# The last block's second MLP layer, norm, turning and logits, taken token tile by token tile

## What was changed

The four tiles of the last block get a unit of work each, with a PSUM bank for each tile's second layer, two banks in turn for the turned rows and one for the logits. ScalarE takes a square root of one column for each tile; VectorE takes a reciprocal and a normalisation for each tile, in the order sum 0, norm 0, sum 1, sum 2, norm 1, sum 3, norm 2, norm 3. The ten products on zeros between the second layer and the turning are gone. The store of the sum waits for the four new sums, and the DMA queue on SyncE waits for one more stored chunk in the first step. The table of bank turns loses the units of the last block that no longer use it. `run_steps`, the search and all behind it are as before.

```diff
 
-MLP_UNITS, LN_UNITS = ["w1_0", "w1_1", "w1_2", "w1_3", "w2_0", "w2_1"], ["tr0", "tr1", "lg"]
+LAST_UNITS = ["w1_0", "w1_1", "w1_2", "w1_3"]
 PIECES = [f"w1_{m}{n}" for n in range(2) for m in range(4)] + [f"w2_{t}{d}" for t in range(QT) for d in range(2)]
...
         order += [(u, n // NG - 1) for _, u in plan(n) if u != "neg"]
-    order += [(u, NB - 1) for u in MLP_UNITS + LN_UNITS]
+    order += [(u, NB - 1) for u in LAST_UNITS]
     return {key: k for k, key in enumerate(order)}
...
         merged = sem("merged")
+        w2_filled, sum_done, rows_turned, rows_copied = (
+            sem("w2_filled"), sem("sum_done"), sem("rows_turned"), sem("rows_copied"))
+        logit_filled, logits_copied = sem("logit_filled"), sem("logits_copied")
         neg_top = small[0:EX, 2:3]
...
         ps_l = [*(ps_s[:, i, :] for i in range(3)), ps_a[:, 2, :]]
+        turn_banks, logit_bank = [ps_s[:, 1, :], ps_s[:, 2, :]], ps_v[:, :]
         tail_banks = [ps_m[:, :], ps_a[:, 0, :], ps_a[:, 1, :], ps_a[:, 2, :]]
...
             def store_x2(b):
-                wait(sp, spare_free, b.use("w2_1" if b.n0 == STEPS - 1 else PIECES[-1]) + 1)
+                if b.n0 == STEPS - 1:
+                    sp.wait_ge(sum_done, QT)
+                else:
+                    wait(sp, spare_free, b.use(PIECES[-1]) + 1)
                 sp.dma_start(out[bass.ds(b.block(scale=QB), QB), :].rearrange("(t p) d -> p t d", p=128),
...
                     relay_k(2)
+                    sp.wait_ge(stored[9], 32)
                 if s.n0 == 1:
...
                     wait(act, spare_filled, b.use(name) + 1)
-                    if s.n0 == STEPS:
-                        for t in range(QT):
-                            rows, at = slice(t // 2 * SECOND, t // 2 * SECOND + EX), TOP + t % 2 * 128
-                            last = act.activation(finalists[rows, at:at + 128],
-                                                  ps_m[32 * t:32 * t + EX, 0:128], ACT.Identity, bias=bg_sb[rows, :])
-                        last.then_inc(last_logits, 1)
                     for t in range(QT):
...
-            def router_std(b):
-                wait(act, ln_mean, b.block(1, QT) + NB * QT)
-                act.activation(std[:, 0:QT], moments[:, 0:QT, 1], ACT.Sqrt, bias=eps[:, :]).then_inc(ln_std, 1)
 
...
             act.activation(att_t[HG * DH:128, 1, :], ps_s[HG * DH:128, 1, :], ACT.Copy).then_inc(heads_in, 1)
-            for name in MLP_UNITS:
+            for name in LAST_UNITS:
                 unit(past, name)
-            router_std(last)
-            for name in LN_UNITS:
-                unit(past, name)
+            def copy_rows(t):
+                act.wait_ge(rows_turned, t + 1)
+                act.activation(xn2_t[:, :, t * 128:(t + 1) * 128],
+                               turn_banks[t % 2][:, 0:2 * 128].rearrange("p (k n) -> p k n", k=2),
+                               ACT.Copy).then_inc(rows_copied, 1)
+            def copy_finalists(t):
+                act.wait_ge(logit_filled, t + 1)
+                rows, at = slice(t // 2 * SECOND, t // 2 * SECOND + EX), TOP + t % 2 * 128
+                act.activation(finalists[rows, at:at + 128], logit_bank[32 * t:32 * t + EX, 0:128],
+                               ACT.Identity, bias=bg_sb[rows, :]).then_inc(last_logits, 1)
+            def deviation(t):
+                act.wait_ge(ln_mean, (NB - 1) * QT + NB * QT + t + 1)
+                act.activation(std[:, t:t + 1], moments[:, t, 1:2], ACT.Sqrt, bias=eps[:, :]).then_inc(ln_std, 1)
+            for t in range(QT - 1):
+                deviation(t)
+            copy_rows(0)
+            copy_rows(1)
+            deviation(QT - 1)
+            copy_finalists(0)
+            copy_finalists(1)
+            copy_rows(2)
+            copy_rows(3)
+            copy_finalists(2)
+            copy_finalists(3)
+            for t in range(QT):
+                at = last.block(scale=QB) + t * 128
+                act.activation(logits[:, at:at + 128], logit_bank[32 * t:32 * t + EX, 0:128], ACT.Identity,
+                               bias=bg_sb[0:EX, :]).then_inc(logits_copied, 1)
 
             act.wait_ge(negtop_ready, 1)
-            act.wait_ge(spare_free, len(ORDER))
+            act.wait_ge(logits_copied, QT)
             act.activation(xn_t[0:EX, 0:T], logits[:, :], ACT.Exp, bias=neg_top,
...
             last, past = Step(STEPS - 1), Step(STEPS)
-            for name in MLP_UNITS:
-                unit(past, name)
-                if name.startswith("w2_"):
-                    router_stats(last, int(name[3]))
-            for half in range(2):
-                router_norm(last, half)
-            dve.wait_ge(last_logits, 1)
+            def last_sum(t):
+                before = (NB - 1) * QT + NB * QT + t
+                if t == 0:
+                    dve.wait_ge(x2_free, 16 * (NB - 1) + 1)
+                    dve.wait_ge(ln_out, before)
+                    dve.wait_ge(x_biased, T // 128)
+                dve.wait_ge(w2_filled, t + 1)
+                dve.scalar_tensor_tensor(out=x2[:, t, :], in0=tail_banks[t][:, 0:D], scalar=gate[:, 0:1],
+                                         in1=x_in[:, (NB - 1) * QT + t, :], op0=ALU.mult, op1=ALU.add
+                                         ).then_inc(sum_done, 1)
+                dve.wait_ge(sum_done, t + 1)
+                dve.bn_stats(stats[:, t, :], x2[:, t, :]).then_inc(ln_stat, 1)
+                dve.wait_ge(ln_stat, before + 1)
+                dve.bn_aggr(moments[:, t, :], stats[:, t, :]).then_inc(ln_mean, 1)
+            def last_norm(t):
+                if t == 0:
+                    dve.wait_ge(xn2_free, 16 * (NB - 1) + 1)
+                dve.wait_ge(ln_std, t + 1)
+                dve.reciprocal(rstd[:, t:t + 1], std[:, t:t + 1]).then_inc(ln_rstd, 1)
+                dve.wait_ge(ln_rstd, 2 * NB - 1 + t + 1)
+                dve.tensor_scalar(xn2[:, t, :], x2[:, t, :], moments[:, t, 0:1], rstd[:, t:t + 1],
+                                  ALU.subtract, ALU.mult).then_inc(ln_out, 1)
+            last_sum(0)
+            last_norm(0)
+            last_sum(1)
+            last_sum(2)
+            last_norm(1)
+            last_sum(3)
+            last_norm(2)
+            last_norm(3)
+            dve.wait_ge(last_logits, QT)
             top_rounds(top_v, top_pos, finalists[:, :], top_step)
...
                     bank_turn((name, b.n0 // NG))
-                wait(pe, spare_free, b.use(name if s.n0 < STEPS else first_of(name)))
+                wait(pe, spare_free, b.use(name))
                 if name.startswith("w1_"):
...
                 last_w1(m, 1)
-            for name in MLP_UNITS:
-                if name.startswith("w2_"):
-                    unit(past, name)
-            stay_awake(10)
-            for name in LN_UNITS:
-                unit(past, name)
-            pe.wait_ge(spare_free, len(ORDER))
+            def last_w2(t):
+                if t == 0:
+                    pe.wait_ge(spare_free, len(ORDER))
+                for k in range(4):
+                    last = pe.matmul(tail_banks[t][:, 0:D], hidden[:, k, t * 128:(t + 1) * 128], w2_sb[:, k, :],
+                                     start=k == 0, stop=k == 3)
+                last.then_inc(w2_filled, 1)
+            def turn_rows(t):
+                pe.wait_ge(ln_out, (NB - 1) * QT + NB * QT + t + 1)
+                if t >= 2:
+                    pe.wait_ge(rows_copied, t - 1)
+                for k in range(2):
+                    last = pe.transpose(turn_banks[t % 2][:, k * 128:(k + 1) * 128], xn2[:, t, k * 128:(k + 1) * 128],
+                                        ident[:, :])
+                last.then_inc(rows_turned, 1)
+            def last_logit(t):
+                pe.wait_ge(rows_copied, t + 1)
+                for k in range(2):
+                    last = pe.matmul(logit_bank[32 * t:32 * t + EX, 0:128], wg_sb[:, k, :],
+                                     xn2_t[:, k, t * 128:(t + 1) * 128], start=k == 0, stop=k == 1)
+                last.then_inc(logit_filled, 1)
+            for t in range(QT):
+                last_w2(t)
+                if t == 2:
+                    turn_rows(0)
+            turn_rows(1)
+            last_logit(0)
+            last_logit(1)
+            turn_rows(2)
+            turn_rows(3)
+            last_logit(2)
+            last_logit(3)
+            pe.wait_ge(sum_done, QT)
+            pe.wait_ge(logits_copied, QT)
             pe.wait_ge(top_step, 15)
```

## The computation

```python
def xattn(x, y):                                  # x: layernorm of the tokens
    out = attention(x @ Wq + bq, y @ Wk + bk, y @ Wv + bv)
    h = relu(out @ W1 + b1)
    return h @ W2 + b2                            # the second MLP layer
def ffn(x):                                       # x: layernorm of the tokens
    logits = x @ Wg + bg                          # 16 experts
    probs = softmax(logits, axis=tokens)
    vals, idx = top_k(probs.T, 64)                # 64 tokens for each expert
    h = three_layers(x[idx])
    return zeros.at[idx].add(h * vals)
x = x + tanh(g_xattn) * xattn(layernorm(x), ctx)
x = x + tanh(g_ffn) * ffn(layernorm(x))
```

## Where the time went without the edit

| | before |
|---|---|
| median of 3 runs | 779.03 us (776.14 to 781.03) |
| the profiled execution | 779.39 us, span 777.6 us, mean granted TensorE clock 0.963 |
| TensorE (PE) busy | 707.3 us, 91% of the span |
| VectorE (DVE) busy | 600.2 us, 77% |
| ScalarE (ACT) busy | 518.7 us, 67% |
| GpSimd (POOL) busy | 107.9 us, 14% |
| chain that ended last, by engine | PE 80%, DVE 6%, ACT 6%, DMA 3%, issue 2% |

### Profiler output for the unedited kernel

How to read it: one execution, slowest core, us unless ns; L and a number is a source line. 1 busy time by engine, 2 the same in 40 slices (tenths; PEclk the granted TensorE clock), 3 DMA queues, 4 the chain that set the end, 5 groups by cost and what they waited for, 6 DMA issues and landing times.

```text
span 777.6 us, 12284 instructions
## 1 busy us (share of the span) xinstructions
PE 707.3 (91%) x4492; PEld 316.8 (41%) x4492; DVE 600.2 (77%) x1191; ACT 518.7 (67%) x1033; POOL 107.9 (14%) x114
## 2 busy tenths in 40 slices
PE   8899999999999999999999999999999999856950
PEld 5654433333333434443344354434445322344520
DVE  2278899999999888999898899988878975355420
ACT  2636387878888887778878877787776888530200
POOL 1223100000501000003010000301000301253560
PEclk8999899999999999999999999999999999988995
DMA  5775491030401101010121010103000631594235
GB/s 152 211 144 181 112 120 31 1 91 2 137 7 52 29 1 29 2 30 1 40 75 29 2 29 2 29 2 112 5 25 2 218 111 32 171 291 129 38 33 111
DMA packets 42808, 54.86 MB, mean 71 GB/s; under 512 B 7098, under 2 KB 33739, under 8 KB 42364
## 3 DMA queue, kind: packets, MB, share of 16 engines
q1 hardware_dynamic: 39084, 47.97, 22.8%
q0 software_dynamic: 2576, 5.25, 3.7%
q10 hardware_dynamic: 1088, 0.85, 0.5%
HBM read 35.36 MB, written 18.24 MB: 69 GB/s over the span
## 4 chain that ended last, share of the span: by engine, by line
PE 80%; DVE 6%; ACT 6%; DMA 3%; issue 2%; POOL 0%; SPq 0%; POOLq 0%; ACTq 0%
PE ps_v L1473 25%; PE ps_s L1488 16%; PE ps_a L1379 16%; PE ps_s L1330 4%; DVE cmax L1075 3%; PE ps_a L1417 3%; PE ps_a L1412 3%; ACT region L969 2%; PE ps_s L1624 2%; PE ps_a L1384 2%; PE ps_s L1353 1%; PE ps_s L1318 1%; ACT split_own L969 1%; DMA ctx_sb<-in_ctx_t 1%; PE ps_a L1445 1%
## 5 line engine op out<-in xcount | busy, mean ns | idle before, releaser
L1075 DVE TENSOR_REDUCE cmax<-ps_a 128x1 f32<-128x512 f32 x768 | 483.2, 683 | 61.9 <-PE ps_a L1379 57.2
L969 ACT ACTIVATE region<-ps_s 128x512 f32<-128x512 f32 (+1 forms) x543 | 289.6, 602 | 78.7 <-PE ps_s L1488 77.3
L1488 PE MATMUL ps_s<-rows 50*128 50x512 f32 (+1 forms) x807 | 289.8, 446 | 9.4 <-ACT region L969 6.2
L1379 PE MATMUL ps_a<-rows 48*128 48x512 f32 x768 | 272.9, 446 | 3.4 <-DVE cmax L1075 1.9
L1488 PEld LDWEIGHTS ps_s<-rows 50*128 50x128 f32 (+1 forms) x807 | 128.9, 183 | 121.4 <-ACT region L969 78.0
L1379 PEld LDWEIGHTS ps_a<-rows 48*128 48x128 f32 x768 | 124.3, 186 | 130.3 <-DVE cmax L1075 106.7
L969 ACT ACTIVATE split_own<-ps_s 128x512 f32<-128x512 f32 (+1 forms) x264 | 142.2, 601 | 36.3 <-PE ps_s L1488 33.4
L1473 PE MATMUL ps_v<-region 128*17 128x512 f32 (+1 forms) x1112 | 148.7, 607 | 2.1 <-ACT region L969 1.4
L1473 PE MATMUL ps_v<-split_own,region 128*17 128x512 f32 (+1 forms) x552 | 72.6, 598 | 0.8 <-ACT split_own L969 0.8
L776 POOL TENSOR_SCALAR std<-moments 128x4 f32<-128x4 f32 x3 | 0.7, 231 | 275.5 <-DVE moments L1019 275.5
L1318 PE MATMUL ps_s<-zeros 128*128 128x256 f32 x96 | 26.8, 444 | 12.4 <-DVE finalists L1221 10.6
(11 more groups left out here) (165 smaller groups left out, 505.3 us busy)
## 6 DMA issues: line engine op xcount, KB each, us to landing
region<-in_ew SPq DMA_DIRECT2D x10, 1024.0 KB, 11.1
rows<-q_scr SPq DMA_DIRECT2D x32, 128.0 KB, 2.8
rows<-k_scr SPq DMA_DIRECT2D x6, 400.5 KB, 12.5
rows<-q_scr SPq DMA_DIRECT2D x32, 64.0 KB, 2.8
odd_sum<-zeros SPq DMA_DIRECT2D x1, 2048.0 KB, 7.9
out<-x SPq DMA_DIRECT2D x4, 512.0 KB, 6.1
out<-odd_sum POOLq DMA_DIRECT2D x1, 2048.0 KB, 12.9
att_raw<-pv_raw SPq DMA_DIRECT2D x60, 32.0 KB, 2.0
```

The source lines that it names most:

```text
L969: act.activation(probs(s, kt)[0:keys, h, :], score_bank(s, j)[0:keys, :], ACT.Exp, scale=SCALE).then_inc(exp_done, 1)
L1075: dve.reduce_max(into[:, h % 2, h // 2, t, c:c + 1], bank, AX.X).then_inc(a_free, 1)
L1379: last = pe.matmul(bank, scores_of(q_rows[s.g][rows, h // 2, t * 128:(t + 1) * 128]), scores_of(k_rows[s.g][rows, h // 2, c * 512:(c + 1) ...
L1488: pe.matmul(score_bank(s, j)[0:keys, :], scores_of(k_rows[s.g][rows, h // 2, kt * 128:kt * 128 + keys]), scores_of(q_rows[s.g][rows, h // ...
```

## Forecast, written ahead of the run

The chain of waits through the last block's second MLP layer to VectorE's search was taken as the bound: 4.0 us sooner, less half a microsecond for other arrivals, gave 775.5 us, range 772.5 to 779.5 us.

## Timing with the edit

Faster: a run takes 0.53% less time than it did.

| | before | after |
|---|---|---|
| median of 21 runs | 781.03 us (776.14 to 787.25) | 776.75 us (773.98 to 791.77) |
| ratio after to before | | 0.9947, 95% interval 0.9927 to 0.9967 |
| the profiled execution | 779.39 us, span 777.6 us | 775.24 us, span 773.4 us |
| mean granted TensorE clock | 0.963 | 0.962 |
| TensorE (PE) busy | 707.3 us | 704.6 us |

The kernel is 0.53% faster, about 4.1 us. Over 21 runs the kernel before has a median 2.0 us above that of the three runs ahead of the prediction, 779.03 us. The last line of the table is the stretch that the change rewrites, from the first product of the second MLP layer to VectorE's first search instruction: 3.97 us shorter.

What follows compares the result with a forecast made beforehand.

Steps and rivals of the forecast that it cites:

- The stretch and its sum: Last block, second MLP layer's start to VectorE's search start: 11.6 us instead of 15.6, so 4.0 us sooner.
- The layer with a turning inside: Second MLP layer on TensorE, tile 0's turning, 0.3 us, ahead of tile 3's products: ends near 7.5 us.
- the last tile's sum and statistics with two normalisations: VectorE behind the layer: tile 3's sum and statistics 1.1 us, normalisations of tiles 2 and 3 with two reciprocals 1.3 us.
- What follows, turning, copy, evictions and handshakes: Last normalisation to the search: turning 0.3 us, copy 0.5 us, two evictions 0.8 us, handshakes 0.1 us.
- two evictions one behind the other: Last step before the search: two evictions at 0.37 us each, put at 0.8 us.
- One tile's turning: Behind the last normalisation, ahead of the copy: estimated at 0.3 us.
- its copy: Behind the last turning: copy of half a row block, estimated at 0.5 us.
- The fillers: Ten products between second MLP layer and turnings, 4.32 us on the chain, said to nearly coincide with VectorE's serial work.
- What was taken off for other arrivals: Behind the search: half a microsecond off the gain, as the later gather also waits for row stores whose start stays unmoved.
- The way to a slower end: Without fillers TensorE's clock falls to 0.50; turnings, logits, fourth tile's products double, experts begin slow: about 784 us; slower by over 1%, 0.04.

## Review

### Why the prediction was right

The forecast was 775.5 us, a gain of 3.5 us on 779.03 us, in the range 772.5 to 779.5; measured were 776.75 us against 781.03 us and a gain of 0.53%, about 4.1 us (0.33% to 0.73%). That the time lies in the range says little, since 779.03 us lies in it too; what the forecast got right is the stretch from the start of the second MLP layer to the start of VectorE's search. The main cause of the gain: VectorE's sums, statistics and normalisations of the early tiles run under the second MLP layer, and turning, copying and logits follow tile by tile, so that the search starts 11.62 us after the layer's start instead of 15.59 us. Taking the overlap away alone, with all else left cut by tile, made the stretch 16.95 us, with the last normalisation 4.60 us later. That run also gave up the sums and statistics that the kernel before had under the layer already (1.50 us there, 2.3 us by tile), and its clock fell ahead of the search (0.73 us); with these taken off, an estimated 2.3 to 3.8 us of the 3.97 us are the overlap that the change added.

**The stretch and its sum.** The prediction put the search at 11.6 us behind the layer's start and got 11.62. That it is so close is partly luck. The layer with a turning inside was put at 7.5 us and took 7.42; the last tile's sum and statistics with two normalisations were put at 2.4 us and took 2.21. What follows, turning, copy, evictions and handshakes, was put at 1.7 us and took 1.99. Here the sum has no term for the logits, which stood between the last copy and the last eviction for some 0.7 us (689.00 to 689.71), and it has two evictions one behind the other, 0.8 us, where only one of 0.37 us stood on the chain: that of tile 2 ran under tile 3's logits. One tile's turning took 0.44 us, for which 0.3 us was put, and its copy 0.38 us for 0.5. So errors cancel, among the terms and between the parts.

**The fillers.** The prediction said that the ten filler products, 4.32 us on the chain, coincide with VectorE's serial work. With them removed from the kernel before and nothing else changed, the turnings started 4.39 us behind the layer instead of 4.40, and the kernel took a median of 780.33 us against 780.29 (ratio of the runs 1.0027, 0.9994 to 1.0059). The chain names the releaser that ended last; here VectorE had ended only 0.06 us earlier. The fillers did one thing: without them the turnings ran at a granted clock of 0.50, and turnings to search took 1.25 us longer.

**What was taken off for other arrivals.** Half a microsecond was put aside for row stores that the gather behind the search waits for. None of it was spent: search to experts is 21.63 us in both traces. The stores' start indeed did not move, but the later store was down 1.2 us ahead of the slots that the search writes, so by an estimate from this trace some 1.2 us more could be gained before this wait would end last. That was the mis-sized term: a gain of 3.5 us was forecast, 3.97 us was there in the stretch.

**The way to a slower end.** The prediction's danger was TensorE's clock falling once the fillers were gone, in the turnings or at the start of the experts. Neither happened in the change, where TensorE has products among VectorE's steps and the clock stayed at 1.00 up to the search. But both can happen: the kernel before without fillers showed 0.50 in the turnings, and the change without overlap showed 0.70 in its last 5.6 us ahead of the search, then 0.63 and 0.50 over the first 6.9 us of the experts. The Trainium skill, "TensorE: Matmul & The Clock Gate", Part 1, says that the clock has two states, half and full rate, and that activity decides between them. The windows of 1.00 and 0.50 agree.

**What the parts are worth.** By the windows, VectorE's part behind the layer gave 2.19 us and the turnings to the search 2.02 us, with 0.24 us paid for the turning inside the layer. Held back until all four tiles were normalised, the turnings cost 2.11 us of the gain. With VectorE's order made plain, each normalisation right behind its own sum, 0.86 us was lost, as the reciprocals of the last three tiles then waited 0.36 us each for ScalarE's square root too. These stretches, like all here, are from one execution of each kernel. The split by tile has a price, 1.12 us more of VectorE's busy time in the stretch (6.27 us for 5.15), most of it paid under the layer.

### What to carry to other kernels

When a serial tail follows a long product, cut it by tile and start it under the product: what stays behind is the last tile's share and the fixed cost of each step, which can be estimated from the whole-block rows before anything is built. Write down every step of the last tile, since a step that is left out, as the logits were here, can hide behind another that is counted twice. A filler that the chain of waits names is not a gain before the rows of the other engines are seen: look when they were done. For a change of half a per cent, compare the same stretch in each trace, since an execution's total also holds clock falls in places that the change does not touch.

### What the runs showed of the hardware

TensorE's clock can differ much later than the edit. In two of the six traces, those of the change without overlap and of the change with all turnings behind all normalisations, whose search started latest (697.6 and 697.3 us), the granted clock fell to 0.50 some 6 us behind the written slots, in the first expert products (0.63 and 0.59 in the first 3 us, then 0.50), and the stage up to the last merge took 47.7 and 47.9 us where the other four traces have 44.9 to 45.7 us. The fillers ahead of it were the same in number in all six, but not in time: the ten during the search took 6.1 us in these two traces, with TensorE idle for 0.8 and 0.9 us behind them, and 6.5 to 7.0 us in the other four, with at most 0.5 us idle. Whether that sets the fall off was not tested.

TensorE's clock also fell where work was missing. With the fillers taken out of the kernel before, it averaged 0.73 over the 4.35 us in which TensorE had nothing to do, and in the 5.3 us of turnings and logits that followed it stayed at 0.50 although TensorE was busy for 3.0 of them.

Of VectorE, one tile of the sum (256 elements from PSUM) took 0.48 us against 0.75 us for two in one instruction, and a round trip to ScalarE for a square root of one column held it for 0.36 to 0.43 us, 0.29 us of which is the square root. ScalarE's load of the table for it took 1.28 us, under the layer in both kernels. The Trainium skill, "ScalarE: Activation LUTs", What ACT_TABLE_LOAD costs, gives 1283 ns for it.
